# A convolution layer with soft experts on eight cores: the kept columns stored in 41 small transfers in place of 16 larger ones

## Chip, cores and metric

The kernel runs on the 8 cores of one Trainium2 chip. The metric is the time of one execution in microseconds, device time of the slowest core; lower is better. Every core runs the same program on its own 32 of the 256 output channels; the host only lays data out.

## What is computed

```python
y = conv_general_dilated(x, dw_w, window_strides=(1, 1), padding=((1, 1), (1, 1)),
                         feature_group_count=C)              # depthwise 3x3
y = relu(batchnorm(y, bn1_scale, bn1_bias))                  # over N, H, W
q = einsum('nchw,dc->ndhw', y, proj_w) + proj_b
dist2 = |q|^2 + |prototypes|^2 - 2 q.prototypes              # 4 experts
weights = softmax(-|gamma| * dist2, axis=1)
mixed = einsum('neohw,nehw->nohw', einsum('nchw,eoc->neohw', y, expert_w), weights)
out = relu(batchnorm(mixed, bn2_scale, bn2_bias) + x)
```

x is 32 x 256 x 56 x 56, float32. Both batch norms need the statistics of the whole batch, so the work falls into three stages.

## The kernel before

**First stage.** The image is cut into patches of 8 x 8 positions; a column is one patch of one image, 1568 in all. For each of 128 channel pairs TensorE computes the convolution (L525, L535), ScalarE copies it out of PSUM (L732), VectorE measures it (L875), and SyncE stores 1344 of the 1568 columns to `conv_scratch` in DRAM (L446). GpSimd copies the other 224, the "kept" columns, within SBUF (L683). At the end of the stage SBUF holds the kept columns of all 128 pairs in three regions: 7 pairs in `ring`, 87 in `arena`, 34 in `resid`.

**Second stage.** The pixels are cut into 99 units: one of 2 tiles of 128 pixels, one of 6, and 97 of 8. Units 0 to 84 read `conv_scratch`, units 85 to 98 the kept columns, which have to be in DRAM (`conv_of_last_columns`) by then. A unit runs so:

- SyncE loads its columns, 1024 KB in two or three DMAs (L455; the first three units L433; five DMAs or so for units from 85 on). Three slots hold loads: the load of unit u + 3 is issued when TensorE has ended unit u (`unit_done`), which frees the slot.
- ScalarE applies batch norm and ReLU in place in two instructions, the unit's "y" (L751, `make_y`). In its order the y of unit u + 1 stands ahead of the squares of unit u.
- TensorE multiplies y with experts, projection and prototypes (L617): 4 instructions per tile in the trace, so 32 for a unit of 8 tiles.
- ScalarE and VectorE make the gates and the mixture (L762, L765, L935 to L954), which stays in SBUF.

Two further kinds of DMA stand in SyncE's order among the loads. A **flush** (`flush`, L462) stores the kept columns of some pairs from SBUF to DRAM, 224 columns (896 bytes) for each partition and pair; an **x piece** (`load_own`, L458) is 784 KB of the core's own x for the third stage, of which ten are loaded in the second stage, into space that the kept columns leave. The 7 pairs in `ring` are flushed before the loop of units. The others follow by the table `TO_FLUSH`, each entry a first pair and a count; the x pieces follow by `OWN_AT`. Before the first x piece SyncE waits for all flushes to have landed (`kept_out`). The loop over units in SyncE's block, from L469, sets the order; everything in it is issued into one DMA queue by one engine:

```python
for u in range(FIRST_UNITS, UNITS - CV_SLOTS):
    sp.wait_ge(unit_done, u + 1)
    load_conv(u + CV_SLOTS)
    if u >= FLUSH_FROM and (u - FLUSH_FROM) % 2 == 0 and (u - FLUSH_FROM) // 2 < len(TO_FLUSH):
        flush(*TO_FLUSH[(u - FLUSH_FROM) // 2])
    if u == FLUSH_FROM + 2 * FLUSHES:
        sp.wait_ge(kept_out, 16 * (1 + len(TO_FLUSH)))
    if u in OWN_AT:
        load_own(OWN_AT.index(u))
```

With `FLUSH_FROM` = 4 and `FLUSH_PAIRS` = 8 there are 16 flushes, 14 of 896 KB, one of 784 and one of 224, at u = 4, 6, ... 34; the x pieces stand at u = 36, 42, ... 90.

**Third stage.** Statistics of the mixture, then scale, shift, residual and ReLU, and the output is stored. All ten early x pieces are needed there, and not before.

Of the kernel before, what the change touches and what calls it, by code (L numbers as in the profile page):

```python
# [49 lines left out]
PAIRS = C // 2  # L50
# [66 lines left out]
UNITS = len(TILES_OF)  # L117
CV_SLOTS = 3
# [2 lines left out]
EXPERT_COLS = E * OWN  # L121
COLUMNS = EXPERT_COLS + D + E
TILE_AT = BANK // 2
FLUSHES = 16
FLUSH_FROM = FIRST_UNITS + 1
FLUSH_PAIRS = PAIRS // FLUSHES
RESID_PAIRS = 34
RING_PAIRS = COLS // KEPT
FIRST_OF = [0, RING_PAIRS, PAIRS - RESID_PAIRS, PAIRS]
TO_FLUSH = [(i, min(FLUSH_PAIRS, end - i)) for begin, end in zip(FIRST_OF[1:], FIRST_OF[2:]) for i in range(begin, end, FLUSH_PAIRS)]  # L130
assert len(TO_FLUSH) <= FLUSHES
BLOCK_ENDS = [33, 65, 84, 93, UNITS]


# [2 lines left out]
PIECE = PIECE_TILES * OWN  # L137
R_SLOTS, RING_SLOTS, LATE_SLOTS = 5, 4, 5
EARLY = R_SLOTS + LATE_SLOTS
OWN_AT = [FLUSH_FROM + 2 * FLUSHES + 6 * i for i in range(EARLY)]  # L140
X_PLACES = R_SLOTS + RING_SLOTS + LATE_SLOTS
PE_PIECES = [1, 3, 5, 7, 9, 11, 14]
POOL_SCALES = PE_PIECES[5:]
# [22 lines left out]
def build(nc, x, x_last_row, x_last_col, taps, term_masks, taps_place, bn1s, bn1b, proj, projT, projb, protoT, gamma,  # L166
# [8 lines left out]
    with ctx:  # L175
# [36 lines left out]
        def kept_columns(first, count=1):  # L212

            region = sum(first >= begin for begin in FIRST_OF[1:])
            at = first - FIRST_OF[region]
            return (kept_in_ring, kept_first, kept_second)[region][:, at:at + count]
# [170 lines left out]
        def _(sp):  # L387
# [65 lines left out]
            def load_conv(u):  # L453
                for run, there in conv_runs(u):
                    sp.dma_start(y_of(u)[:, :, there], run).then_inc(cv_in[u % CV_SLOTS], 16)  # L455

            def load_own(i):
                sp.dma_start(x_res(i), x_own[:, i * PIECE:(i + 1) * PIECE].rearrange("p (t o) -> p t o", o=OWN)  # L458
                             ).then_inc(x_res_in[i % X_PLACES], 16)

            def flush(first, count):
                sp.dma_start(kept_by_position[:, first:first + count], kept_columns(first, count)).then_inc(kept_out, 16)  # L462
# [6 lines left out]
            for u in range(FIRST_UNITS, UNITS - CV_SLOTS):  # L469
                sp.wait_ge(unit_done, u + 1)  # L470
                load_conv(u + CV_SLOTS)
                if u >= FLUSH_FROM and (u - FLUSH_FROM) % 2 == 0 and (u - FLUSH_FROM) // 2 < len(TO_FLUSH):
                    flush(*TO_FLUSH[(u - FLUSH_FROM) // 2])
                if u == FLUSH_FROM + 2 * FLUSHES:
                    sp.wait_ge(kept_out, 16 * (1 + len(TO_FLUSH)))
                if u in OWN_AT:
                    load_own(OWN_AT.index(u))

# [600 lines left out]
```

## Time and profile before

| What | Value |
|---|---|
| Runs | 1236.72, 1236.20, 1241.05 us; median 1236.72 |
| Profiled execution, its own time | 1239.36 us |
| Its span (slowest core, 5) | 1237.5 us |
| Spans of the cores | 1219.3 to 1237.5 us |
| Busy share of the span | PE 94%, PEld 65%, DVE 81%, ACT 69%, POOL 25% |
| DMA | 340.94 MB, mean 275 GB/s |

The span is from the first to the last instruction on the slowest core; the profiled execution's own time is 1.9 us longer. PE is TensorE's matmuls, PEld its weight loads, DVE is VectorE, ACT ScalarE, POOL GpSimd, SP SyncE. SPq stands for instructions of SyncE's sequencer, which issues DMAs. The second stage of core 5 lies between about 634 and 1171 us. A DMA's landing is counted from its issue.

### The profile page before, as it was taken

What the parts mean: (1) busy time and instruction counts of PE and PEld (TensorE: products, weight loads), DVE (VectorE), ACT (ScalarE), POOL (GpSimd) and SP (SyncE); (2) the same over time, 40 slices, a digit from 0 to 9 for tenths busy, and PEclk for the clock granted to TensorE, in tenths of its full rate; (3) what the DMA queues carried; (4) which work ended last, traced back from release to release, by engine and by line L of the source; (5) the groups of instructions that cost most, each with busy time, mean ns of one, the idle gap of its engine ahead of it and who ended that gap; (6) DMA issues with size and microseconds to landing.
All of it is one profiled execution on the core that took longest, in us unless ns stands there. A gap on an engine that the chain in (4) does not pass through costs nothing.

```text
span 1237.5 us, 27135 instructions; the slowest of 8 cores (1219.3 to 1237.5 us)
## 1 busy us (share of the span) xinstructions
PE 1163.0 (94%) x11076; PEld 801.8 (65%) x11076; DVE 999.3 (81%) x2056; ACT 858.3 (69%) x772; POOL 313.7 (25%) x404
## 2 busy tenths in 40 slices
PE   8987999999999999999978999999999999999868
PEld 5433434443343344434358999999999999999834
DVE  8776878787887888878857777788888888888897
ACT  5875878888898888878865565565556655556535
POOL 5442343555344554543400000000000000000066
PEclk9998999999899999989989999999999999999989
DMA  6987999999899999999977899886767777677557
GB/s 193 335 291 251 326 325 302 336 328 325 308 326 324 333 332 328 324 320 326 342 259 225 234 278 273 273 274 224 220 228 231 230 230 226 216 217 216 154 209 323
DMA packets 156579, 340.94 MB, mean 275 GB/s; under 512 B 44516, under 2 KB 104872, under 8 KB 148264
## 3 DMA queue, kind: packets, MB, share of 16 engines
q1 hardware_dynamic: 148392, 338.72, 83.8%
q0 software_dynamic: 8064, 0.50, 0.5%
q8 instruction: 88, 1.44, 0.5%
q14 instruction: 35, 0.29, 0.1%
HBM read 223.52 MB, written 115.61 MB: 274 GB/s over the span
## 4 chain that ended last, share of the span: by engine, by line
PE 68%; DMA 18%; DVE 5%; ACT 4%; issue 2%; SPq 1%; DVEq 0%
PE psum L617 33%; PE psum L525 22%; DMA taps_x_kept_then_mixture<-in_x 13%; PE psum L535 11%; DMA n_conv_then_y_then_x_own<-conv_scratch 4%; ACT taps_x_kept_then_mixture L710 2%; SPq L455 1%; DMA n_conv_then_y_then_x_own<-conv_of_last_columns 1%; ACT n_conv_then_y_then_x_own L751 1%; DVE taps_x_kept_then_mixture L989 1%; DVE psum L987 1%; PE psum L555 1%; PE psum L637 0%; PE psum L649 0%; DMA taps_x_kept_then_mixture<-conv_scratch 0%
## 5 line engine op out<-in xcount | busy, mean ns | idle before, releaser
L617 PE MATMUL psum<-xperts_projection_linear,n_conv_then_y_then_x_own 128*128 128x196 f32 x3072 | 514.9, 330 | 5.9 <-ACT n_conv_then_y_then_x_own L751 5.6
L617 PEld LDWEIGHTS psum<-xperts_projection_linear,n_conv_then_y_then_x_own 128*128 128x128 f32 x3072 | 510.6, 190 | 10.0 <-ACT n_conv_then_y_then_x_own L751 10.0
L525 PE MATMUL psum<-taps_x_kept_then_mixture 128*32 128x392 f32 (+2 forms) x4608 | 384.4, 477 | 38.1 <-ACT taps_x_kept_then_mixture L710 28.6
L710 ACT ACTIVATE taps_x_kept_then_mixture<-taps_x_kept_then_mixture 16x2688 f32<-16x2688 f32 x128 | 311.6, 2434 | 53.1 <-DMA taps_x_kept_then_mixture<-in_x 52.5
L525 PEld LDWEIGHTS psum<-taps_x_kept_then_mixture 128*32 128x32 f32 x4608 | 180.9, 112 | 243.7 <-issue 230.4
L833 DVE COPY taps_x_kept_then_mixture<-taps_x_kept_then_mixture 32x2688 f32<-32x2688 f32 x128 | 203.0, 1587 | 99.6 <-DMA taps_x_kept_then_mixture<-in_x 98.3
L875 DVE BATCH_NORM_STATS2 ept_and_stats_then_x_own<-n_conv_then_y_then_x_own 128x6 f32<-128x392 f32 x512 | 252.4, 556 | 22.7 <-ACT n_conv_then_y_then_x_own L732 19.3
L751 ACT ACTIVATE n_conv_then_y_then_x_own<-n_conv_then_y_then_x_own,affine 128x1024 f32<-128x1024 f32 x192 | 226.7, 1227 | 11.2 <-DMA n_conv_then_y_then_x_own<-conv_scratch 9.2
L732 ACT ACTIVATE n_conv_then_y_then_x_own<-psum 128x1568 f32<-128x1568 f32 x128 | 188.5, 1473 | 34.0 <-PE psum L535 25.9
L535 PE MATMUL psum<-taps_x_kept_then_mixture,and_projection_and_shift 32*32 32x392 f32 (+1 forms) x2048 | 193.1, 448 | 0.0
L693 POOL TENSOR_TENSOR ept_and_stats_then_x_own<-ept_and_stats_then_x_own,affine 128x1568 f32<-128x1568 f32 (+2 forms) x5 | 14.1, 2845 | 558.2 <-DVE and_projection_and_shift L976 558.2
L765 ACT ACTIVATE exps<-distance_beyond_nearest,gamma_signs 128x32 f32<-128x32 f32 (+1 forms) x99 | 31.8, 321 | 156.4 <-DVE distance_beyond_nearest L941 156.3
L949 DVE TENSOR_TENSOR taps_x_kept_then_mixture<-psum,gates 128x1024 f32<-128x1024 f32 (+1 forms) x99 | 120.1, 1214 | 3.4
L683 POOL COPY taps_x_kept_then_mixture<-n_conv_then_y_then_x_own 128x224 f32<-128x224 f32 x87 | 59.0, 678 | 237.5 <-ACT n_conv_then_y_then_x_own L732 237.5
L535 PEld LDWEIGHTS psum<-taps_x_kept_then_mixture,and_projection_and_shift 32*32 32x32 f32 x2048 | 51.6, 104 | 91.4 <-issue 91.4
L358 POOL DMA_DIRECT2D taps_x_kept_then_mixture<-in_x_last_row x126 | 98.2, 779 | 5.0 <-DVE taps_x_kept_then_mixture L844 3.2
L762 ACT ACTIVATE taps_x_kept_then_mixture<-psum 128x512 f32<-128x512 f32 (+1 forms) x99 | 58.6, 591 | 53.0 <-PE psum L617 52.8
L359 POOL DMA_DIRECT2D taps_x_kept_then_mixture<-in_x_last_col x126 | 90.4, 718 | 0.0
L953 DVE TENSOR_TENSOR taps_x_kept_then_mixture<-taps_x_kept_then_mixture 128x512 f32<-128x512 f32 (+1 forms) x99 | 67.7, 684 | 3.0
L937 DVE TENSOR_REDUCE q_norm<-taps_x_kept_then_mixture 128x8 f32<-128x512 f32 (+1 forms) x99 | 66.4, 671 | 0.2 <-issue 0.2
L935 DVE TENSOR_TENSOR distances<-psum,constant_of_distance 128x32 f32<-128x32 f32 (+1 forms) x99 | 19.0, 192 | 46.8 <-ACT taps_x_kept_then_mixture L762 46.0
L954 DVE TENSOR_TENSOR taps_x_kept_then_mixture<-taps_x_kept_then_mixture 128x256 f32<-128x256 f32 (+1 forms) x99 | 41.8, 422 | 3.4
(128 smaller groups left out, 532.0 us busy)
## 6 DMA issues: line engine op xcount, KB each, us to landing
taps_x_kept_then_mixture<-in_x SPq DMA_DIRECT2D x128, 784.0 KB, 10.6
conv_scratch<-n_conv_then_y_then_x_own SPq DMA_DIRECT2D x128, 672.0 KB, 10.8
n_conv_then_y_then_x_own<-conv_scratch SPq DMA_DIRECT2D x32, 560.0 KB, 5.4
n_conv_then_y_then_x_own<-conv_scratch SPq DMA_DIRECT2D x15, 784.0 KB, 5.8
n_conv_then_y_then_x_own<-conv_of_last_columns SPq DMA_DIRECT2D x52, 224.0 KB, 3.6
out<-taps_x_kept_then_mixture SPq DMA_DIRECT2D x14, 784.0 KB, 4.3
conv_of_last_columns<-taps_x_kept_then_mixture SPq DMA_DIRECT2D x10, 896.0 KB, 9.3
ept_and_stats_then_x_own<-in_x_own SPq DMA_DIRECT2D x7, 784.0 KB, 6.6
```

The source lines that it names most:

```text
L358: queue.dma_start(x_ring[CORNER_LAST_ROW, s, :, DOWN:COLS - N], x_last_row[p, across - 2:across, :, N:]).then_inc(landed[s], 16)
L359: queue.dma_start(x_rows[CORNER_LAST_COL, s, GRID - 1::GRID, GRID_ROW - N:], x_last_col[p, SIDE:, GRID - 1::GRID]).then_inc(landed[s], 16)
L525: nc.tensor.matmul(psum[p % 2][h * POS + a * EDGE:h * POS + (a + 1) * EDGE, j * BANK + first:j * BANK + end], taps_at[:, block % 2, 2 * (p ...
L535: done = nc.tensor.matmul(psum[p % 2][to:to + EDGE, j * BANK:j * BANK + n], far_taps[:, block % 2, 2 * (p % BLOCK_PAIRS) + h, :], x_ring[f ...
L617: done = nc.tensor.matmul(unit_psum(u)[:, t, 0:COLUMNS], y_of(u)[:, g, t * P:(t + 1) * P], weights[:, g, :], start=g == 0, stop=g == G - 1)
L710: nc.scalar.activation(x_ring[BELOW_AT:BELOW_AT + len(TOP), p % X_SLOTS, :, 0:DOWN], x_ring[BASE_AT:BASE_AT + len(TOP), p % X_SLOTS, :, GR ...
L732: nc.scalar.activation(stage[:, p % STAGE_SLOTS].rearrange("p (j q) -> p j q", q=SUB), psum[p % 2][:, :].rearrange("p (j q) -> p j q", q=B ...
L751: nc.scalar.activation(here, here, ACT.Relu, bias=aff1[:, 1, g:g + 1], scale=aff1[:, 0, g:g + 1]).then_inc(y_ready, 1)
L833: nc.vector.tensor_copy(x_rows[BESIDE_AT:P, s, :, 0:GRID_ROW - N], x_rows[BASE_AT:BASE_AT + QUAD, s, :, N:]).then_inc(beside_copied, 1)
L875: done = nc.vector.bn_stats(st1[:, p % STAGE_SLOTS, 6 * j:6 * (j + 1)], stage[:, p % STAGE_SLOTS, j * SUB:(j + 1) * SUB])
L949: nc.vector.tensor_tensor(prod[:, 0:n], here[:, :, 0:EXPERT_COLS].rearrange("p t (e o) -> p t e o", e=E), gates[:, 0:n].unsqueeze(3).broad ...
L953: step(nc.vector.tensor_tensor(prod[:, 0:n, 0:E // 2], prod[:, 0:n, 0:E // 2], prod[:, 0:n, E // 2:], ALU.add))
```

## The change

Two things in SyncE's order of the second stage. A flush now carries three channel pairs (336 KB) in place of eight, and one follows every unit's load from u = 4 on in place of every second; there are 41, at u = 4 to 44 (29 for the 87 pairs in `arena`, 12 for the 34 in `resid`, the last of one pair). The wait for all flushes stands at u = 45, and the ten x pieces follow every fifth unit, u = 45, 50, ... 90, in place of every sixth from 36. The bytes are the same. The order on TensorE, VectorE, ScalarE and GpSimd is the same row for row; SyncE has 25 rows more.

```diff
-FLUSHES = 16
 FLUSH_FROM = FIRST_UNITS + 1
-FLUSH_PAIRS = PAIRS // FLUSHES
+FLUSH_PAIRS = 3
 ...
-assert len(TO_FLUSH) <= FLUSHES
+FLUSHED_AT = FLUSH_FROM + len(TO_FLUSH)
 ...
-OWN_AT = [FLUSH_FROM + 2 * FLUSHES + 6 * i for i in range(EARLY)]
+OWN_AT = [FLUSHED_AT + 5 * i for i in range(EARLY)]
+assert OWN_AT[-1] < UNITS - CV_SLOTS
 ...
-                if u >= FLUSH_FROM and (u - FLUSH_FROM) % 2 == 0 and (u - FLUSH_FROM) // 2 < len(TO_FLUSH):
-                    flush(*TO_FLUSH[(u - FLUSH_FROM) // 2])
-                if u == FLUSH_FROM + 2 * FLUSHES:
+                if FLUSH_FROM <= u < FLUSHED_AT:
+                    flush(*TO_FLUSH[u - FLUSH_FROM])
+                if u == FLUSHED_AT:
                     sp.wait_ge(kept_out, 16 * (1 + len(TO_FLUSH)))
                 if u in OWN_AT:
                     load_own(OWN_AT.index(u))
```

**The first flushes on SyncE.** A row is one DMA; 128x8x224 is partitions x pairs x columns, 128x2x560 partitions x halves x columns; a row marked with `unit_done` starts the load of the next unit. Before, from the load of unit 7 (two of its three DMAs) to the second flush:

```order
L455 DMA _then_conv_then_y_then_x_own<-conv_scratch 128x2x560
L455 DMA _then_conv_then_y_then_x_own<-conv_scratch 128x2x448
L462 DMA conv_of_last_columns<-taps_x_kept_then_mixture 128x8x224
L455 DMA _then_conv_then_y_then_x_own<-conv_scratch 128x2x336 [waits unit_done]
L455 DMA _then_conv_then_y_then_x_own<-conv_scratch 128x2x560
L455 DMA _then_conv_then_y_then_x_own<-conv_scratch 128x2x128
L455 DMA _then_conv_then_y_then_x_own<-conv_scratch 128x2x656 [waits unit_done]
L455 DMA _then_conv_then_y_then_x_own<-conv_scratch 128x2x368
L462 DMA conv_of_last_columns<-taps_x_kept_then_mixture 128x8x224
```

With the change, from the same row:

```order
L455 DMA _then_conv_then_y_then_x_own<-conv_scratch 128x2x560
L455 DMA _then_conv_then_y_then_x_own<-conv_scratch 128x2x448
L462 DMA conv_of_last_columns<-taps_x_kept_then_mixture 128x3x224
L455 DMA _then_conv_then_y_then_x_own<-conv_scratch 128x2x336 [waits unit_done]
L455 DMA _then_conv_then_y_then_x_own<-conv_scratch 128x2x560
L455 DMA _then_conv_then_y_then_x_own<-conv_scratch 128x2x128
L462 DMA conv_of_last_columns<-taps_x_kept_then_mixture 128x3x224
L455 DMA _then_conv_then_y_then_x_own<-conv_scratch 128x2x656 [waits unit_done]
L455 DMA _then_conv_then_y_then_x_own<-conv_scratch 128x2x368
L462 DMA conv_of_last_columns<-taps_x_kept_then_mixture 128x3x224
```

The first flush is in the same place and three eighths of the size, and behind the load of unit 8, where none stood, there is one too.

**The last flushes and the first x piece on SyncE.** Before, from the load at u = 33 to the wait for all flushes and the x piece at u = 36:

```order
L455 DMA _then_conv_then_y_then_x_own<-conv_scratch 128x2x448 [waits unit_done]
L455 DMA _then_conv_then_y_then_x_own<-conv_scratch 128x2x576
L455 DMA _then_conv_then_y_then_x_own<-conv_scratch 128x2x208 [waits unit_done]
L455 DMA _then_conv_then_y_then_x_own<-conv_scratch 128x2x560
L455 DMA _then_conv_then_y_then_x_own<-conv_scratch 128x2x256
L462 DMA conv_of_last_columns<-kept_and_stats_then_x_own 128x2x224
L455 DMA _then_conv_then_y_then_x_own<-conv_scratch 128x2x528 [waits unit_done]
L455 DMA _then_conv_then_y_then_x_own<-conv_scratch 128x2x496
L455 DMA _then_conv_then_y_then_x_own<-conv_scratch 128x2x64 [waits unit_done]
L455 DMA _then_conv_then_y_then_x_own<-conv_scratch 128x2x784
L455 DMA _then_conv_then_y_then_x_own<-conv_scratch 128x2x176
L458 DMA kept_and_stats_then_x_own<-in_x_own 128x1568 [waits kept_stored]
```

With the change, from the flush at u = 43 to u = 46:

```order
L462 DMA conv_of_last_columns<-kept_and_stats_then_x_own 128x3x224
L455 DMA _then_conv_then_y_then_x_own<-conv_scratch 128x2x720 [waits unit_done]
L455 DMA _then_conv_then_y_then_x_own<-conv_scratch 128x2x304
L462 DMA conv_of_last_columns<-kept_and_stats_then_x_own 128x224
L455 DMA _then_conv_then_y_then_x_own<-conv_scratch 128x2x256 [waits unit_done]
L455 DMA _then_conv_then_y_then_x_own<-conv_scratch 128x2x768
L458 DMA kept_and_stats_then_x_own<-in_x_own 128x1568 [waits kept_stored]
L455 DMA _then_conv_then_y_then_x_own<-conv_scratch 128x2x16 [waits unit_done]
L455 DMA _then_conv_then_y_then_x_own<-conv_scratch 128x2x560
L455 DMA _then_conv_then_y_then_x_own<-conv_scratch 128x2x448
L455 DMA _then_conv_then_y_then_x_own<-conv_scratch 128x2x336 [waits unit_done]
```

Before, the loads at u = 35 and u = 36 stand between the last flush and the wait; with the change only the load at u = 45 does. Ahead of the wait stands, as before, the unit's own load, and behind it the x piece.

## Rows read from the trace of the kernel before

**Rows 1.** the chain of waits on core 5: start us, us, what

```profile
640.92 25.55 PE psum L617 x152
...
666.49 0.52 SPq L455
...
667.86 10.81 DMA n_conv_then_y_then_x_own<-conv_scratch
...
681.12 33.81 PE psum L617 x192
...
714.95 0.52 SPq L455
...
716.19 7.63 DMA n_conv_then_y_then_x_own<-conv_scratch
...
726.27 10.89 PE psum L617 x64
...
835.16 260.31 PE psum L617 x1568
```

**Rows 2.** waits on core 5, 640 to 840 us: us, times, longest

```profile
ACT n_conv_then_y_then_x_own L751 <- DMA n_conv_then_y_then_x_own<-conv_scratch: 9.2, 10, 3.3
...
PE psum L617 <- ACT n_conv_then_y_then_x_own L751: 5.4, 7, 2.5
```

**Rows 3.** busy time of core 5 in three stretches, us

```profile
core 5: us, PE busy (x) PEld busy (x) DVE busy (x) ACT busy (x) POOL busy (x), PEclk, DMA share, GB/s
681.00:691.00 10.00, 9.88 (x49) 9.88 (x50) 5.67 (x17) 4.13 (x8) 0.00 (x0) 0.83 0.63 129
690.00:835.00 145.00, 143.43 (x855) 141.08 (x853) 115.29 (x297) 85.81 (x107) 0.00 (x0) 1.00 0.90 275
860.00:1060.00 200.00, 200.00 (x1208) 200.00 (x1207) 172.04 (x434) 119.92 (x151) 0.00 (x0) 1.00 0.70 222
```

**Rows 4.** instructions on core 5, 888 to 897 us: start us, us, what

```profile
888.52 7.11 SPq L455 DMA_DIRECT2D n_conv_then_y_then_x_own<-conv_scratch  x5
...
896.25 1.23 ACT L751 ACTIVATE n_conv_then_y_then_x_own<-n_conv_then_y_then_x_own,affine 128x1024 f32<-128x1024 f32 x1
```

**Rows 5.** flushes of core 5: issue ns min/median/max; landing us

```profile
L462 SPq DMA_DIRECT2D conv_of_last_columns<-taps_x_kept_then_mixture x11: 368/587/878, 663.0 to 777.3; - x11
...
DMA to landing us min/median/max: 6.0/9.2/11.6
```

**Rows 6.** DMAs issued 661 to 664 us: KB each, us to landing

```profile
conv_of_last_columns<-taps_x_kept_then_mixture SPq DMA_DIRECT2D x1, 896.0 KB, 10.6
...
n_conv_then_y_then_x_own<-conv_scratch SPq DMA_DIRECT2D x1, 448.0 KB, 8.3
n_conv_then_y_then_x_own<-conv_scratch SPq DMA_DIRECT2D x1, 16.0 KB, 2.0
```

**Rows 7.** the same from 915 to 917 us

```profile
n_conv_then_y_then_x_own<-conv_scratch SPq DMA_DIRECT2D x2, 512.0 KB, 4.5
```

**Rows 8.** the same from 909.5 to 912 us, behind an x piece

```profile
n_conv_then_y_then_x_own<-conv_scratch SPq DMA_DIRECT2D x1, 48.0 KB, 5.5
```

**Rows 9.** the chain of waits on core 7, 634 to 860 us

```profile
638.33 27.68 PE psum L617 x152
...
676.87 32.12 PE psum L617 x192
...
851.89 8.23 PE psum L617 x48
```

**Rows 10.** span and granted clock of cores

```profile
core 3: 1233.3 us, clock 0.973
...
core 5: 1237.5 us, clock 0.975
...
core 7: 1234.6 us, clock 0.973
```

## Prediction

> **What bounds the kernel now.** I read the chain of waits first: which work ended last, piece by piece, and where it leaves TensorE. In the second stage it is TensorE's matmuls (L617), broken a few times by a load, its y on ScalarE, and TensorE again [rows 1]. From 835.16 us the chain is one run of 1568 instructions in 260.31 us, 49 units of 32, so **5.31 us per unit** where nothing disturbs.
>
> With that measure the earlier part can be priced. Unit 1 starts at 640.92 and unit 8 at 681.12: units 1 to 7 are 6.75 full units (unit 1 has 6 tiles), 35.9 us at that pace, and took 40.2: 4.3 lost. Of this 0.3 lies in the first 152 instructions (4.75 units, 25.55 us). The rest is one wait: the load of unit 8, issued from 666.49, whose last DMA took 10.81 us. Units 8 to 15 (681.12 to 726.27) took 45.15 for 42.5: 2.65 lost. Units 16 to 35 (726.27 to 835.16) took 108.9 for 106.2: 2.65 lost, **0.13 per unit**. In all core 5 lost 9.6 us before 835 us [rows 1].
>
> The waits say the same from the other side: y waited ten times for a load, 9.2 us, and TensorE for y 5.4 us [rows 2]; a restart costs a little more than the gap itself. Then the stretches, as a check on cause: from 690 to 835 us, with flushes, the DMA share is 0.90 and TensorE is busy 143.43 of 145 us; from 860 to 1060, with x pieces and no flush, it is 0.70, and TensorE is busy 200 of 200 [rows 3]. So what the change touches bounds the kernel only while the flushes run, and lightly.
>
> **The deadline of a load.** The load issued at 888.52 belongs to the unit whose y starts at 896.25 without having waited [rows 4]: a load that has landed **7.7 us** after its first issue costs nothing. The load issued from 714.95 landed at 716.19 + 7.63 = 723.82 us, 8.9 us after it, and TensorE restarted late at 726.27 [rows 1]. A load with no flush about: its two DMAs landed a median 4.5 us after their own issue, 5 to 5.5 after the first [rows 7]. Behind an x piece of 784 KB the last part landed 5.5 us after its own issue [rows 8], some 1.2 us behind the first part's issue (two issues of 0.6): 6.7, still in time.
>
> **The flushes, per unit of DMA time.** From 860 to 1060 us the queue moved 222 GB/s x 200 us = 44.4 MB in 0.70 x 200 = 140 us of share: 3.15 us per MB, 3.3 us for a load of 1024 KB (1.05 MB). From 690 to 835 us it moved 39.9 MB in 130.5 us. About 12.0 MB of it are flushes (13 issued there, two of them short, and most of one before), the other 27.9 MB cost 87.9 us at the first rate, and the flushes 42.6: 3.55 us per MB, **3.3 us for 896 KB** [rows 3]. A flush of 336 KB by bytes is **1.2 us**. Two units with one flush now ask 6.6 + 3.3 = 9.9 us in 10.6 (0.93). With the change each unit asks 3.3 + 1.2 = 4.5 us in 5.31 (**0.85**). What was asked in 32 units is asked in 41, and no unit's DMAs exceed its own time, as load and flush did (6.6 against 5.31).
>
> **What each edit costs or gives.**
>
> - Start of the stage. The load of unit 8 is the first one behind a flush. That flush becomes 560 KB smaller (0.57 MB), 2.1 us by its rate. The flush itself took 10.6 us to land and the 448 KB of unit 7's load just ahead of it 8.3 [rows 6], so both share the engines, and part of the stall is this load's own. I take 2.1 of the 4.0 us as gained, with 0 and 4.0 as ends.
> - The clock after that stall. From 681 to 691 us the granted clock is 0.83, after TensorE had stood waiting; from 690 it is 1.00 [rows 3], its upper level. Of units 8 to 15's 2.65 us, eight times 0.13 is 1.05 and the rest, 1.6, goes with the stall. With the shorter stall I take it as gone; it may stay.
> - Units 8 to 44. The late loads now are those behind a flush. By share of DMA time, 0.85 lies nearer to 0.93 (0.13 us lost per unit) than to 0.70 (nothing): in a straight line 0.09. But the alternation goes too, and it makes the latest loads: a load behind 1.2 us of flush, against 5.5 alone, comes at about 6.7 even if the whole flush delays it, ahead of 7.7. I take 0.05 per unit, nearer to nothing, ends 0 and 0.13. Units 8 to 35: 1.4; 36 to 44, undisturbed today: 0.5.
> - 25 more issues by SyncE, 0.59 us each [rows 5]. They stand behind the unit's load and ahead of a wait for TensorE: three load issues and one flush are 2.4 us of 5.31. Free; without that cover, 0.6 us on each next load, still within the slack of 1.0 at 6.7.
> - The wait for all flushes at u = 45. Queued behind it are the x piece and the load after the end of unit 46. The last flush is issued about 1.8 us after unit 44 ended; flushes of now land in 6.0 to 11.6 us [rows 5], and unit 46 ends 10.6 after unit 44. At 6 to 8 us it is free, at 11.6 it delays one load by 2.8 us, of which 1.0 is slack. This flush has one pair, so I take nothing.
> - x pieces every fifth unit: the share of DMA time goes from 0.70 to 0.71 (2.5 us of piece over 26.6 in place of 31.9 us), and TensorE lost nothing at 0.70. Nothing. The last piece is issued at u = 90 as before, so the third stage sees no change.
>
> **Sum for core 5:** left over 0.3 + 1.9 + 1.4 + 0.5 = 4.1 of 9.6 us: 5.5 gained, 1237.5 to 1232.0. But the time is that of the slowest core, and core 7 stands 2.9 us behind it [rows 10]. Its chain: unit 8 starts at 676.87 and unit 40 at 851.89, 175.0 us for 32 units of 5.31, 170.0: 5.0 lost, and 0.2 before (units 6 and 7, 10.9 for 10.6). The 2.5 us that its first 152 instructions took too long (27.68) hold no wait for a load, and stay [rows 9]. With 41 x 0.05 = 2.0 left it gains 3.2: 1234.6 to 1231.4. So the slowest core would still be core 5, and this execution would go from 1239.4 to 1233.9.
>
> The median of the runs shown is 2.6 us below the profiled execution. How much of core 5's start is in a usual run I can't see, so I take the middle between the gains of cores 5 and 7: 4.4 us, 1236.7 to **1232.3 us** (-0.35%).
>
> **A rule against the change.** What the rows show: the flush's 896 KB cost 3.3 us of DMA share, and a single DMA of 16 KB landed 2.0 us after its issue [rows 6], which bounds a part that doesn't depend on size: between 0 and 2.0 us. The Trainium skill ("DMA: Bandwidth & Descriptors", Anatomy of one DMA) fits one DMA issued from GpSimd by about 2.0 us plus its bytes at 436 GB/s, and advises transfers of 1 MiB. By that fit 16 flushes of 4.1 us would become 41 of 2.8, some 49 us more DMA time, if those 2 us held the queue.
>
> **The rivals.**
>
> 1. *All waits go.* If 6.7 us is in truth the latest landing, nothing is lost after the start, and the stall of unit 8 goes with it: core 5 gains 9.3, core 7 5.2. Middle as before: 7.3, **1229.4 us**. For it: the x pieces, more than twice the size, cost nothing on core 5 [rows 3, 8]. Against: one load right ahead of a first flush took 8.3 us with nothing queued before it [rows 6], and with the change each load has one behind it.
> 2. *The waits are spread, not removed.* Each load shares the engines with the flush issued right behind and the rest of the one before; the loss stays 0.13 per unit, over 41 units: 5.3 us, as core 7 has now. Only core 5's start gains: **1236.0 us**.
> 3. *Slower: the part of a flush that doesn't shrink.* If 2.0 us of the 3.3 are fixed and hold the queue, a small flush costs 2.0 + 3/8 of 1.3 = 2.5 us, a unit 5.8 in place of 5.31; 41 x 0.47 = 19 us more, less the 5.2 lost now: 14, **1250.5 us**. It decides once load and flush pass 5.31, a fixed part over 1.25 us. Against: four or more DMAs of a unit go through the queue in 5.3 us today, and a load of two parts lands in hardly less than one part's time and the issues between [rows 7]. For: no flush of this size is in the trace. The fit of the Trainium skill's page named above puts the same 2.0 us beside every DMA; it is that page's form of this rival.
> 4. That the flushes don't happen as said: the order of SyncE shows that they do, so it has no share.
>
> **Chances.** Forecast 0.5 (its own range 1230 to 1235); rival 1 0.2; rival 2 0.2; rival 3 0.1. The range of 1228 to 1238.5 holds the first three with their bounds, and leaves out rival 3 and the edges. About 0.5% is what a measurement of this kernel can tell from no change: 1230.5 and 1242.9. Faster by more: most of rival 1 and the low edge of the forecast, 0.25. Slower by more: rival 3, 0.1. Within: 0.65.
>
> **What would show it.** DMA share about 0.85 over the whole of 690 to 870 us, with no stretch of 0.90. Waits of y for loads between 640 and 880 us of some 3 to 4 us in place of 9.2, the stall at unit 8 about 2 us, no clock of 0.83 behind it. Landings of a load's last part near 6 to 7 us after the first issue, all alike. Small flushes landing in 5 to 8 us. Wrong if loads land past 7.7 in most units (rival 2, or 3 if the pace leaves 5.31), if the wait at u = 45 delays the load behind it, or if waits turn up after 880 us, where the x pieces are closer.

## The result

| Kernel | Runs | Median us | Lowest us |
|---|---|---|---|
| before | 22 | 1238.05 | 1233.79 |
| changed | 22 | 1235.01 | 1232.41 |

The ratio is **0.9977, 95% interval 0.9966 to 0.9988**: the change makes the kernel 0.23% faster, 2.8 us. The forecast was 4.4 us. Two of the 22 runs of the kernel before were in a slow state (1328.80 and 1343.63 us): the median in the table holds them, the ratio leaves them out. Its interval is 0.11% to either side, so this is a small gain, clear of noise, and not the outcome that the prediction held likeliest under its name of "within 0.5%, no change that can be told".

The spans of the cores in the profiled execution, whose own time is 1232.4 us, differ by more than the whole gain:

```profile
core 1: 1225.5 us, clock 0.981
...
core 5: 1230.6 us, clock 0.976
```

Core 5 is again the slowest, at 1230.6 us against 1237.5 [rows 10]. That difference of 6.9 us is not the change alone. The core reached the squares of unit 3, ahead of every flush that the change touches, 1.9 us earlier (654.0 us against 655.9). The other 5 us were won at the stall of unit 8, which was larger than usual before: from unit 3 to 8 the core lost 0.5 us against 6.0 (see below).

The chain of waits of the changed kernel on core 5, start us, us, what:

```profile
637.43 32.42 PE psum L617 x184
...
669.87 0.52 SPq L455
...
670.43 8.27 DMA n_conv_then_y_then_x_own<-conv_scratch
...
681.16 10.89 PE psum L617 x64
...
702.85 32.17 PE psum L617 x192
...
745.71 64.26 PE psum L617 x384
...
811.19 7.94 DMA n_conv_then_y_then_x_own<-conv_scratch
...
821.58 48.52 PE psum L617 x291
```

The first restart is at 681.16 us, for unit 9 (184 instructions are units 1 to 6; the load issued at their end is that of unit 9), and the load behind the first flush, that of unit 8, holds nothing up. From 681.16 to 821.58 us, units 9 to 34, 26 units of 5.31 us are 138.1 us and took 140.4: 2.3 lost, 0.09 per unit, where units 16 to 35 lost 0.13 before [rows 1]. The loads in the first and the last gap of the chain landed 8.8 us after their first issue (670.43 + 8.27 against 669.87) and 9.1 us (811.19 + 7.94; two issues of 0.6 stand ahead of that DMA). Loads still come late, only less often: TensorE restarts some 2.45 us behind such a landing (678.70 to 681.16), and two units take 10.62, so a load begins to cost time from about 8.2 us after its first issue. The waits say so, from 640 to 840 us (us, times, longest):

```profile
ACT n_conv_then_y_then_x_own L751 <- DMA n_conv_then_y_then_x_own<-conv_scratch: 4.3, 7, 1.3
...
PE psum L617 <- ACT n_conv_then_y_then_x_own L751: 1.9, 3, 1.0
```

Before, they were 9.2 us in ten times and 5.4 in seven [rows 2]. The stretches of core 5:

```profile
core 5: us, PE busy (x) PEld busy (x) DVE busy (x) ACT busy (x) POOL busy (x), PEclk, DMA share, GB/s
681.00:691.00 10.00, 9.84 (x59) 9.85 (x60) 7.21 (x20) 5.81 (x9) 0.00 (x0) 1.00 0.83 253
690.00:835.00 145.00, 143.70 (x862) 142.32 (x861) 116.74 (x298) 85.72 (x109) 0.00 (x0) 1.00 0.88 257
860.00:1060.00 200.00, 200.00 (x1206) 199.69 (x1206) 171.93 (x437) 120.21 (x151) 0.00 (x0) 1.00 0.73 234
```

From 681 to 691 us the granted clock (the third number from the right) is 1.00, where it was 0.83 behind the long stall [rows 3]. From 690 to 835 us the DMA share is 0.88 at 257 GB/s, against 0.90 at 275: the bytes fell by 7%, the share by 2%. From 860 to 1060 us, with x pieces closer and the last flushes, it is 0.73 and TensorE waits for nothing. The 41 flushes:

```profile
L462 SPq DMA_DIRECT2D conv_of_last_columns<-taps_x_kept_then_mixture x29: 586/587/2098, 661.1 to 811.8; - x29
L462 SPq DMA_DIRECT2D conv_of_last_columns<-ept_and_stats_then_x_own x12: 584/587/608, 816.5 to 876.1; - x12
...
DMA to landing us min/median/max: 4.5/6.9/8.8
```

A small flush lands in 6.9 us as a median, a large one took 9.2 [rows 5]. A single flush issue took 2098 ns, at 710.3 us; TensorE ran on there, in the 192 instructions from 702.85.

### The profile page after: what moved, and what is told of

The parts are those of the page before. It is cut to its first block, busy times and chain, and to the rows that moved or that the text cites. A ratio compares the mean times of both kernels' runs of the same rounds, so it can differ in the third digit from the quotient of the medians.

```text
span 1230.6 us, 27160 instructions; the slowest of 8 cores (1219.9 to 1230.6 us)
## 1 busy us (share of the span) xinstructions
PE 1158.7 (94%) x11076; PEld 800.7 (65%) x11076; DVE 998.9 (81%) x2056; ACT 858.4 (70%) x772; POOL 310.0 (25%) x404
## 4 chain that ended last, share of the span: by engine, by line
PE 68%; DMA 19%; DVE 6%; ACT 4%; issue 2%; SPq 1%; DVEq 0%
PE psum L617 35%; PE psum L525 21%; DMA taps_x_kept_then_mixture<-in_x 14%; PE psum L535 10%; ACT taps_x_kept_then_mixture L710 3%; DMA n_conv_then_y_then_x_own<-conv_scratch 3%; DMA n_conv_then_y_then_x_own<-conv_of_last_columns 1%; DVE taps_x_kept_then_mixture L989 1%; DVE psum L987 1%; SPq L455 1%; PE psum L555 1%; ACT n_conv_then_y_then_x_own L751 1%; DVE taps_x_kept_then_mixture L949 1%; DMA taps_x_kept_then_mixture<-conv_scratch 1%; PE psum L637 0%
## 5 line engine op out<-in xcount | busy, mean ns | idle before, releaser
L683 POOL COPY taps_x_kept_then_mixture<-n_conv_then_y_then_x_own 128x224 f32<-128x224 f32 x87 | 52.7, 606 | 232.9 <-ACT n_conv_then_y_then_x_own L732 232.9
L762 ACT ACTIVATE taps_x_kept_then_mixture<-psum 128x512 f32<-128x512 f32 (+1 forms) x99 | 58.6, 592 | 53.6 <-PE psum L617 53.6
L359 POOL DMA_DIRECT2D taps_x_kept_then_mixture<-in_x_last_col x126 | 87.3, 693 | 0.0
L683 POOL COPY ept_and_stats_then_x_own<-n_conv_then_y_then_x_own 128x224 f32<-128x224 f32 x34 | 25.1, 738 | 92.9 <-ACT n_conv_then_y_then_x_own L732 92.9
```

The costliest lines, as they stand in the source:

```text
L359: queue.dma_start(x_rows[CORNER_LAST_COL, s, GRID - 1::GRID, GRID_ROW - N:], x_last_col[p, SIDE:, GRID - 1::GRID]).then_inc(landed[s], 16)
L683: nc.gpsimd.tensor_copy(kept_columns(p)[:, 0], stage[:, p % STAGE_SLOTS, SENT:COLS]).then_inc(kept_copied, 1)
```

## A measure that is finer than the time

An execution's time is that of one core out of eight, and where a core stands at the end of the first stage decides much of that. So, beside their times, the experiments are read by what TensorE's pace loses in the second stage, on every core: the time from the squares (L762) of one unit to those of a later one, less 5.31 us for each unit between (5.308, the pace of core 5 where nothing waits). The means over the eight cores, one profiled execution each, in us:

| Kernel | pairs per unit | units 3-8 | 8-36 | 36-52 | 52-84 | 84-98 | sum | mean span won |
|---|---|---|---|---|---|---|---|---|
| before | 4 | 1.8 | 4.5 | 0.3 | 0.3 | 0.8 | 7.8 | - |
| before_again | 4 | 0.6 | 5.3 | 0.3 | 0.3 | 1.5 | 7.9 | - |
| x_pieces_alone | 4 | 0.8 | 5.2 | 0.1 | 0.6 | 0.8 | 7.5 | -0.6 |
| four_pairs_every_unit | 4 | 0.3 | 5.5 | 0.6 | 0.2 | 1.5 | 8.1 | 0.9 |
| changed | 3 | 0.3 | 2.2 | 0.4 | 0.4 | 0.8 | 4.0 | - |
| after_again | 3 | 0.4 | 2.0 | 1.2 | 0.3 | 0.9 | 4.8 | 2.6 |
| after_third | 3 | 0.4 | 2.7 | 0.8 | 0.5 | 1.5 | 5.8 | 4.1 |
| three_dmas_of_one_pair | 3 | 0.4 | 2.4 | 1.2 | 0.4 | 0.5 | 4.9 | 1.6 |
| eight_pairs_every_third | 2.67 | 0.8 | 1.8 | 0.7 | 0.4 | 1.4 | 5.0 | 2.9 |
| two_pairs_every_unit | 2 | 0.0 | 0.8 | 0.3 | 0.3 | 2.1 | 3.5 | 3.0 |
| two_pairs_x_whole_ahead | 2 | 0.1 | 0.9 | 0.2 | 1.3 | 0.4 | 2.9 | 5.7 |
| two_pairs_x_halves_ahead | 2 | 0.0 | 1.5 | 0.3 | 0.3 | 0.1 | 2.1 | 6.9 |
| no_flush_in_loop | 0 | 0.0 | 0.2 | 0.2 | 0.4 | 0.3 | 1.2 | 5.0 |
| every_flush_twice | 6 | 0.5 | 6.2 | 2.3 | 0.3 | 1.1 | 10.3 | -3.7 |

`before_again`, `after_again` and `after_third` are the kernel before and the changed kernel once more. The three executions with the change lose 4.0 to 5.8 us, mean 4.9; the two of the kernel before 7.8 and 7.9. The difference, **3.0 us, is 0.24% of the time, and the measured gain is 0.23%**. That they meet so closely is luck: the cores of one execution differ widely (5.1 to 11.1 us in that of the kernel before), which leaves each sum uncertain by 0.4 to 0.7 us, with four pairs by 1.2 (one standard error). The last column is a second reading, from the executions that the ratios use: the mean span of the eight cores, less than that of the kernel before on the same chip by so many us, uncertain by 0.4 to 0.7. It holds the scatter of the first stage, but many executions; it gives the change 2.6 and 4.1 us.

Ratios below are to the kernel before on the same chip. The kernel before itself stood at 1238 us on some chips and at 1249 on others, so medians from different chips aren't compared.

## The experiments

The theory after the result: what a unit loses is set by how late its load lands, and that by the flush traffic; the prediction said by two things at once, the bytes per unit and the lump behind which a load stands. Rivals: bytes alone; lumps alone; a fixed part of every DMA; the x pieces.

**The change again, as a measure, and the two causes taken apart.** Half of the old flush with every load, so that bytes per unit stay as before and only the lumps go:

```diff
 (from the changed kernel)
-FLUSH_PAIRS = 3
+FLUSH_PAIRS = 4
-OWN_AT = [FLUSHED_AT + 5 * i for i in range(EARLY)]
+OWN_AT = [FLUSHED_AT + 1 + 6 * i for i in range(EARLY)]
```

> The changed kernel once more, as the measure for the others of this call. If the change gives what its own runs showed, 0.9977 of the kernel before, between 0.996 and 0.999. In its profile TensorE loses 0.05 to 0.08 us per unit from unit 8 to 47, against 0.16 from 8 to 36 in the kernel before (means over the cores).

> Half of the old flush behind every unit's load: the same bytes in the same units as before (u = 4 to 34, x pieces as before), only evenly spread. If evenness is what counts (the latest loads are those behind a large flush), TensorE loses nearly as little as with three pairs: 2 to 2.5 us from unit 8 to 36 as a mean over the cores, ratio 0.997 to 0.998. If only the bytes per unit count, it loses what the kernel before loses, 4.5 us, ratio 0.999 to 1.001; if my mix of both holds, about 3.3 us and 0.998 to 0.999.

The change again gave 0.9961 (0.9944 to 0.9979). Four pairs with every unit gave **0.9990 (0.9970 to 1.0009)** and lost 5.5 us from unit 8 to 36 (uncertain by 0.7), no less than the old lumps (4.5, 5.3, and 5.2 in `x_pieces_alone` below). The stretch from 690 to 835 us on core 7 (columns as in the fence of the changed kernel), first of the kernel before, then of this one:

```profile
690.00:835.00 145.00, 142.58 (x850) 140.22 (x849) 115.27 (x294) 86.52 (x107) 0.00 (x0) 1.00 0.90 276
...
690.00:835.00 145.00, 140.36 (x838) 138.25 (x837) 111.78 (x287) 82.48 (x105) 0.00 (x0) 1.00 0.91 270
```

TensorE is busy 140.36 of 145 us at 270 GB/s, against 142.58 at 276; core 7 is one of three cores that lost over 7 us here from unit 8 to 36, the eight lost 2.8 to 8.2. From unit 8 on, evenness alone buys nothing that these runs can tell; what it does buy is the start, 0.3 us from unit 3 to 8 against 0.6 to 1.8.

**The old lump, less often.**

```diff
 (from the kernel before)
-OWN_AT = [FLUSH_FROM + 2 * FLUSHES + 6 * i for i in range(EARLY)]
+OWN_AT = [FLUSH_FROM + 3 * FLUSHES + 4 * i for i in range(EARLY)]
-                if u >= FLUSH_FROM and (u - FLUSH_FROM) % 2 == 0 and ...
-                    flush(*TO_FLUSH[(u - FLUSH_FROM) // 2])
+                if u >= FLUSH_FROM and (u - FLUSH_FROM) % 3 == 0 and ...
+                    flush(*TO_FLUSH[(u - FLUSH_FROM) // 3])
-                if u == FLUSH_FROM + 2 * FLUSHES:
+                if u == FLUSH_FROM + 3 * FLUSHES:
```

> The old size, but every third unit (u = 4, 7, ... 49), x pieces every fourth from u = 52: fewer bytes per unit than with the change (2.67 pairs against 3), in the old lumps. If the bytes per unit count alone, as good as the change or better, under 0.05 us lost per unit, ratio 0.997. If the lumps count, each of the 16 flushes still makes the load behind it late by 0.5 to 1 us less the slack: a loss of 4 us over the 48 units as now, ratio 0.999 to 1.001.

**0.9977 (0.9962 to 0.9992)**, and 1.8 us lost from unit 8 to 36. On core 7:

```profile
690.00:835.00 145.00, 143.77 (x865) 143.00 (x864) 116.20 (x299) 85.84 (x109) 0.00 (x0) 1.00 0.83 251
```

With lumps of 896 KB and 2.67 pairs per unit it loses 0.063 us per unit, with small flushes and 3 pairs 0.08: the lumps fall on the same line. This and the run with four pairs decide between the causes, from unit 8 on: **bytes per unit, not lumps**.

**The x pieces alone.**

```diff
 (from the kernel before)
-OWN_AT = [FLUSH_FROM + 2 * FLUSHES + 6 * i for i in range(EARLY)]
+OWN_AT = [FLUSH_FROM + 2 * FLUSHES + 9 + 5 * i for i in range(EARLY)]
```

> Flushes as in the kernel before, x pieces at u = 45, 50, ... 90 as in the change. By my account the x pieces carry nothing: ratio 0.999 to 1.001, and the waits of y for loads after unit 45 as before. If their position gives part of the gain (none stands at u = 36 right behind the last flushes), 0.998; if the closer spacing costs, over 1.001 and more waits after unit 45.

0.9987 (0.9964 to 1.0011): the time can't tell. The losses, 7.5 us in all, are those of the kernel before; the places of the x pieces carry nothing that shows.

**A fixed part of a DMA.** This was rival 3 of the prediction.

```diff
 (from the changed kernel)
-                    flush(*TO_FLUSH[u - FLUSH_FROM])
+                    first, count = TO_FLUSH[u - FLUSH_FROM]
+                    for i in range(count):
+                        flush(first + i, 1)
 (and SyncE waits in kept_out for the larger number of DMAs)
```

> The change, with each flush of three pairs issued as three DMAs of one pair (112 KB): the same bytes at the same units, 121 DMAs in place of 41. It tests the fixed part of a DMA, rival 3 of the prediction. If a part f holds the queue per DMA, each unit asks 2 f more: with f = 2.0 us it would be bound by DMA, 4.5 + 4 = 8.5 us against 5.31, some 130 us slower; with f = 0.4 us it loses as much per unit as before the change or more (share of DMA time 1.0). With f under 0.1 us nothing measurable changes: TensorE loses 0.05 to 0.1 us per unit from 8 to 47, DMA share 0.85 to 0.88, ratio to the kernel before 0.996 to 0.999. That last one is what I expect after three pairs.

0.9980 (0.9956 to 1.0003), 2.4 us lost from unit 8 to 36 against 2.0 to 2.7 with one DMA. 121 DMAs in place of 41 change nothing that these runs can tell, and from 690 to 835 us the DMA share is 0.88 as a mean over the cores against 0.89. The mean spans are less sure: 1.6 us won, where the change won 2.6 and 4.1 on other chips, so a cost of 1 us in all isn't excluded. Two DMAs more per unit, each with a part f that held the queue, would ask as much time as a further 2 f / 0.4 pairs (a pair costs 0.4 us at the price of the prediction). With f = 0.1 us that is half a pair, some 0.05 us per unit by the step from three pairs to four, 1.4 us in 28 units. So f is at most about 0.1 us, an estimate from these runs; the 2.0 us in which 16 KB landed [rows 6] are latency, which the next DMA doesn't wait for.

**No flush at all, and twice as many bytes.**

```diff
 (no_flush_in_loop, from the changed kernel)
-                    flush(*TO_FLUSH[u - FLUSH_FROM])
+                    pass
-                    sp.wait_ge(kept_out, 16 * (1 + len(TO_FLUSH)))
+                    sp.wait_ge(kept_out, 16)
-            rows, width, from_q = ... else (kept_rows, KEPT, SENT)
+            rows, width, from_q = ... else (conv_rows, KEPT, SENT)
 (every_flush_twice, from the changed kernel; again_by_position is a second DRAM tensor)
                     flush(*TO_FLUSH[u - FLUSH_FROM])
+                    first, count = TO_FLUSH[u - FLUSH_FROM]
+                    sp.dma_start(again_by_position[:, first:first + count],
+                                 kept_columns(first, count)).then_inc(kept_out, 16)
-                    sp.wait_ge(kept_out, 16 * (1 + len(TO_FLUSH)))
+                    sp.wait_ge(kept_out, 16 * (1 + 2 * len(TO_FLUSH)))
```

> The bound: no flush in the loop of units, so that the kept columns of 121 pairs are not stored, and the last 14 units read as many bytes in the same pieces from the scratch of the other columns instead (their values are left out of the computation). If late loads from unit 8 to 47 come from flushes alone, TensorE loses under 0.02 us per unit there, and the kernel gains 6 to 7 us on each core against before, 2.5 to 3.5 more than the change: ratio 0.994 to 0.996. If part of it is noise of the loads themselves, 1 us or more stays lost from 8 to 47.

> The change, with every flush written a second time to another DRAM tensor behind the first: six pairs per unit from u = 4 to 44. By my price of 3.55 us per MB a unit asks 3.3 + 2.4 = 5.7 us of DMA, over its 5.31: the stretch becomes bound by DMA at about 5.7 us per unit, 0.4 lost in each of 41, 16 us in all, ratio near 1.010. If a flush costs only as much as a load per byte (3.15), 5.45 us: 6 to 8 us lost, 1.002 to 1.004. If small flushes carry a fixed part, more than 25 us, over 1.018.

The kernel `no_flush_in_loop` leaves out the store of the kept columns of 121 pairs, and its last 14 units read other columns in their place, so its output is not the layer's. Without flushes: **0.9934 (0.9908 to 0.9960)**, 0.2 us lost from unit 8 to 36. On core 7:

```profile
690.00:835.00 145.00, 144.73 (x873) 144.26 (x871) 118.73 (x304) 86.57 (x109) 0.00 (x0) 1.00 0.65 195
```

So the flushes cause nearly all of what is lost there (4.5 to 5.5 us with four pairs per unit), and leaving them out is worth some 0.66%, with 0.40 to 0.92% as its interval. With every flush twice: 1.0024 (1.0000 to 1.0048), 6.2 us lost from 8 to 36 and 2.3 behind. On core 7:

```profile
690.00:835.00 145.00, 143.34 (x841) 138.45 (x840) 113.70 (x290) 85.00 (x105) 0.00 (x0) 1.00 1.02 315
```

The queue moved 315 GB/s with the share at 1.02, and a unit lost only 0.22 us. My price of 3.55 us per MB had said 5.7 us of DMA per unit and so 0.4 lost. The price was nearly right, 1.02 of 5.53 us being 5.6 us. What failed is the step from there to the loss, that a share of 1 is a ceiling: the share is the time of the packets over the time of 16 engines, and it stood at 1.01 or 1.02 on all eight cores, so packets' times overlap. The losses per unit from 8 to 36 (the column divided by 28), over pairs per unit: 0: 0.01; 2: 0.03 to 0.05; 2.67: 0.06; 3: 0.07 to 0.10; 4: 0.16 to 0.20; 6: 0.22. It is a curve that is flat at first, steep between 2 and 4, and no cliff at a share of 1.

The landings say how. Of the loads of units 9 to 36 on the eight cores, these landed more than 8.2 us after their first issue: 1% without flushes, 4% with two pairs per unit, 10% with 2.67 in lumps, 13 to 20% with the change, 36 to 45% with the old lumps, 39% with four pairs every unit, 71% with every flush twice. In the executions of the kernel before, of the change and of four pairs, a unit whose load landed within 8.0 us lost 0.02 to 0.11 us as a mean, past 8.2 us 0.26 to 0.34. The bytes per unit set how many loads pass that line, and each that does costs about the same.

**Further down the curve.** Two pairs per unit, then with the x pieces earlier, whole or halved:

```diff
 (two_pairs_every_unit, from the changed kernel)
-FLUSH_PAIRS = 3
+FLUSH_PAIRS = 2
-OWN_AT = [FLUSHED_AT + 5 * i for i in range(EARLY)]
+OWN_AT = [FLUSHED_AT + 3 * i for i in range(EARLY)]
 (two_pairs_x_whole_ahead)
+OWN_AT = [FLUSHED_AT + 2 * i for i in range(EARLY)]
 (two_pairs_x_halves_ahead)
+OWN_AT = [FLUSHED_AT + i for i in range(2 * EARLY)]
+        def x_landed(i):
+            return 16 * (i // X_PLACES + 1 + (i % X_PLACES < EARLY))
+            def load_own_half(n):
+                i, tiles = n // 2, (slice(0, FIRST_HALF), slice(FIRST_HALF, PIECE_TILES))[n % 2]
+                own = x_own[:, i * PIECE:(i + 1) * PIECE].rearrange("p (t o) -> p t o", o=OWN)
+                sp.dma_start(x_res(i)[:, tiles], own[:, tiles]).then_inc(x_res_in[i], 16)
-                    load_own(OWN_AT.index(u))
+                    load_own_half(OWN_AT.index(u))
 (and TensorE and GpSimd wait for x_landed(i))
```

> Two pairs per unit, 61 flushes at u = 4 to 64, x pieces every third unit from u = 65 to 92. By bytes a unit of the flush stretch asks 3.3 + 0.8 = 4.1 us, 0.77 of its time. If the bytes per unit set the loss (as the two runs with four pairs per unit and eight pairs per three units say), units 8 to 64 lose 0.02 to 0.04 us each, 2 us in all, and the x pieces every third unit (0.8 us of DMA per unit) cost about the same as today's flushes at that share, under 1 us: ratio 0.995 to 0.998, level with the change or 0.5 to 1 us better. If x pieces that close reach into the last 14 units, where loads are five DMAs each, their waits grow from 0.8 us to 2 or more and the gain is spent: 0.998 to 1.0.

0.9965 (0.9943 to 0.9986). From unit 8 to 84 it loses 1.4 us, but 2.1 in the last 14 units. The waits of y there on core 4:

```profile
ACT n_conv_then_y_then_x_own L751 <- DMA n_conv_then_y_then_x_own<-conv_of_last_columns: 4.3, 3, 2.3
```

What the flush stretch gained was in part lost again further on; x pieces beside loads that consist of five DMAs were the suspect, which the next two runs test.

> The changed kernel once more, so that the next two can be set beside it on the same chip. Ratio 0.996 to 0.999; TensorE loses 2.0 to 2.4 us from unit 8 to 36 as a mean over the cores, 4 to 5 us from unit 3 to 98.

> Two pairs per unit at u = 4 to 64 as before, but x pieces every second unit, u = 65, 67, ... 83, so that none is issued beside the loads of the last 14 units, which are five DMAs each. If those x pieces made the 2.1 us that were lost from unit 84 to 98, this falls to 0.3 to 0.5 us as in the run without flushes (two x pieces stood there too, so 0.5), and units 65 to 84 lose 0.5 to 1 us more than now. Sum from unit 3 to 98 about 2.5 to 3 us against 3.5 with x pieces every third unit; ratio 0.994 to 0.997.

> The same with each x piece in two halves of about 392 KB, one with every unit's load from u = 65 to 84. Since the size of a lump was found not to matter and the bytes per unit are the same as with whole pieces every second unit, it should lie within 0.1% of that kernel: sum lost 2.5 to 3 us, ratio 0.994 to 0.997. If lumps matter for x pieces (784 KB behind one load), this one loses 0.5 us less from unit 65 to 84.

On one chip: the change 0.9974 (0.9961 to 0.9987), x pieces whole every second unit 0.9955 (0.9940 to 0.9970), in halves with every unit **0.9931 (0.9919 to 0.9944)**. The last is faster than both kernels of this case, 0.43% below the change by the two ratios, intervals apart; those of whole and halves overlap by a little. Moving the x pieces took the loss of the last 14 units from 2.1 to 0.4 us, as expected. Whole pieces then cost 1.3 us from unit 52 to 84, halves 0.3, and the halves were not expected to differ by more than 0.1% from the whole ones: the ratios differ by 0.24%. Core 3 of the kernel with whole pieces, its waits of y for loads from 985 to 1165 us:

```profile
ACT n_conv_then_y_then_x_own L751 <- DMA n_conv_then_y_then_x_own<-conv_scratch: 2.6, 3, 1.1
...
ACT n_conv_then_y_then_x_own L751 <- DMA n_conv_then_y_then_x_own<-conv_of_last_columns: 1.4, 3, 0.8
```

The eight cores together waited 15.4 us there with whole pieces and 1.4 with halves (five of them never), that is 1.9 and 0.2 per core. Of the loads of units 68 to 84, 10% landed past 8.2 us with whole pieces and 1% with halves. Core 7 from 985 to 1090 us, first with whole pieces:

```profile
985.00:1090.00 105.00, 105.00 (x633) 104.59 (x633) 92.63 (x236) 63.11 (x80) 0.00 (x0) 1.00 0.86 273
```

and with halves:

```profile
985.00:1090.00 105.00, 105.00 (x635) 104.94 (x635) 92.50 (x235) 62.62 (x80) 0.00 (x0) 1.00 0.86 271
```

The rate is the same, 0.86 at 271 to 273 GB/s. So for x pieces the lump counts, by 1 to 1.7 us a core, while for flushes it didn't show. The 0.24% (3 us) between the ratios is more than that: the sums from unit 3 to 98 differ by 0.8 us (the profile with halves lost more from unit 8 to 36, where both kernels are the same), and the mean spans by 1.2, uncertain by 0.7. By these the lump explains about 1 us, and the rest is within what five executions of each leave open.

**The kernel before, again.**

> The kernel before once more, for its profile: how much of what was lost from unit 3 to 8 (1.8 us as a mean over the cores, 5.9 on core 5) is usual. The prediction built a gain of 3.7 us on core 5 on it. If usual, 1.5 to 2 us as a mean again and one core over 4 us; if an accident of that execution, 0.5 to 1 us and no core over 3. From unit 8 to 36 it should lose 4.3 to 5.2 us again.

0.6 us lost from unit 3 to 8 as a mean, 5.3 from 8 to 36. Core 5's chain:

```profile
643.76 29.92 PE psum L617 x160
...
684.63 10.89 PE psum L617 x64
```

Here the first 160 instructions are units 0 to 5, five full units, and took 29.9 us for 26.6, with no wait for a load among them (the granted clock was 0.52 from 645 to 650 us). The unit that waited is again 8, which starts at 684.63: from 673.68 units 6 and 7 took 10.95 us for 10.6. So 0.3 us is lost at the place where the profile of the prediction had 4.0. No core lost over 2 us from unit 3 to 8. The long stall was peculiar to that execution; what made it long there isn't shown.

## The prediction, point by point

- *What bounds the kernel.* Right: TensorE at 5.31 us per unit, broken by loads behind flushes. Without flushes the breaks go.
- *The deadline of 7.7 us.* Safe, but 0.5 us too strict: loads begin to cost time from about 8.2 us. So its sign of being wrong, most loads past 7.7, could not have told: in the kernel before 15 to 23 of the 28 loads of units 9 to 36 passed it, by core, and 5 to 14 with the change. That loads with a small flush about would land at 6.7 us at the latest was wrong: they landed 7.6 us after their first issue as a mean over the cores, 8.0 before (6.0 without flushes).
- *The start.* **This is the step that failed.** It counted 2.1 us for the stall of unit 8 and 1.6 for the clock behind it, 3.7 of the 5.5 us of core 5, and by the middle with core 7, which had none, 1.85 of the forecast's 4.4. As a mean over the cores the start gave 0.7 us (0.6 to 1.8 us lost before in four profiles of kernels with that first flush, 0.3 to 0.4 after). That is 1.15 of the 1.4 us by which 4.4 is above the 3.0 of the profiles; the rest is in the units from 8 on, 2.5 forecast and about 2.2 found. The mechanism was there, stall and clock both went on core 5; only its size was off. Core 5 lost 6.0 us from unit 3 to 8, where the eight cores lost 1.8 as a mean. With 1.8 it would have ended at 1233.3 us, ahead of core 7's 1234.6 [rows 10]: the stall that I priced is what made this core the slowest.
- *The middle of two cores.* The text could not say which core is usual and took the mean of 5.5 and 3.2 us. Core 7's 3.2 is near what the eight cores gave (3.0 by the profiles, 2.8 by the time), by luck: it holds nothing for the start, and the eight cores gave 0.7 there. The term should have been read from all cores, which the trace had.
- *Units 8 to 44.* 0.13 us per unit before and 0.05 after were both too low, 0.18 and 0.08 as means over the cores and executions; the difference was nearly right. The reason given for going below the straight line (0.09), that the alternation of lumps goes, was wrong: four pairs with every unit lost no less than eight with every second. The straight line's 0.09 is near the 0.08 found, but by luck: from the 0.18 that was really lost before, the same line at a share of 0.85 gives 0.12.
- *0.85 of DMA share.* 0.89 as a mean over the cores. Worked out as in the prediction, the small flushes cost about 4.3 us of share per MB as a mean over the cores, the large ones 3.7, and small ones written twice 3.4: share has no fixed price per byte.
- *Units 36 to 52.* A loss of 0.5 us where there was none was forecast; 0.3 before became 0.4 to 1.2.
- *The issues, the wait at u = 45, the x pieces.* Costed at nothing, and nothing shows; the wait was not tried alone, and what it costs lies within the 0.4 to 1.2 us of units 36 to 52.
- *The rivals.* Rival 1, all waits go: no, 2.0 to 2.7 us stay from unit 8 to 36. Rival 2, spread and not removed: no at three pairs, where 0.08 per unit is left of 0.18; at four pairs, the same bytes per unit as before, the loss did stay (by its own terms it would be 1235.7 us, not 1236.0). Rival 3, a fixed part of 1.25 us or more that holds the queue: refuted by 121 DMAs. The fit of the Trainium skill ("DMA: Bandwidth & Descriptors", Anatomy of one DMA) gives about 2.0 us beside the bytes, and that section of the Trainium skill puts most of them down to completion latency rather than setup; so read, the trace agrees, with its 2.0 us for 16 KB [rows 6] and 121 DMAs whose cost can't be seen.
- *What can be told.* **This step failed too.** The text took 0.5%, without a row for it, as what a measurement can tell, and gave 0.65 to "within". The interval came out 0.11% to either side, so the 0.23% is a gain that can be told, and a forecast of 0.35% should have been called faster.

## What to carry to other kernels

Where background transfers share a queue with loads that have a deadline, count the bytes that a unit's time must carry and lower that, before making transfers smaller: at the same bytes per unit, smaller flushes bought only the start, as far as these runs can tell. A stretch that runs free is room: spreading the flushes into it, and the x pieces over what is left ahead of the sensitive last units, gave nearly three times the gain of the change (0.69% against 0.26% on the same chip). Don't price a stall from the slowest core of one execution; it may be the slowest because of it, as here, so read the same stall on all cores.

## What was unexpected of the hardware

- The same share of DMA time means different things. X halves at 0.86 and 271 GB/s, in 20 of the 32 units from 52 to 84, cost 0.3 us in all; flushes at 0.89 and 259 GB/s cost 0.08 us in every unit. A flush is a write to DRAM in rows of 896 bytes, a half piece a read of about 3 KB per partition; which of the two, direction or row, makes the difference wasn't tried.
- The queue had more in it than the kernel used: 315 GB/s over 145 us when every flush was written twice, where 275 had looked close to full at a share of 0.90. The share went to 1.02, so it is no measure of the room that is left.
- The lump mattered for reads of x (784 KB against 392) and, from unit 8 on, not so that these runs show it for writes of kept columns (896 KB against 336 or 448).
